# The rounded x in one packed tile, and x of the step before it in a second one that ScalarE copies

**Trace summary.** One profiled execution on the slowest core, in us unless ns is written; L12 is line 12 of the kernel. 1 busy time (PEld: TensorE's weight loads), 2 busy tenths in 40 slices (PEclk: granted clock), 3 DMA queues, 4 the chain that ended last, 5 costly groups with the idle time before them and its releaser, 6 DMA issues.

```text
span 720.4 us, 16864 instructions
## 1 busy us (share of the span) xinstructions
PE 682.1 (95%) x5382; PEld 545.1 (76%) x5382; DVE 635.5 (88%) x1554; ACT 337.6 (47%) x626; POOL 557.4 (77%) x635
## 2 busy tenths in 40 slices
PE   6789999999999999999999999999999999999673
PEld 4568878778787878878787887888787887778451
DVE  5867999899999999999999999999999999999843
ACT  7614535462554536354563545355453635453121
POOL 3764896979788896978789697978879697877923
PEclk9979999999999999999999999999999999999965
DMA  4302315242332515242341514333252424224231
GB/s 134 89 0 68 83 49 159 62 142 90 106 101 60 170 48 150 75 124 88 83 147 50 158 63 137 95 102 106 56 167 55 149 75 119 90 60 147 56 121 59
DMA packets 79390, 70.12 MB, mean 97 GB/s; under 512 B 40615, under 2 KB 66994, under 8 KB 79302
## 3 DMA queue, kind: packets, MB, share of 16 engines
q1 hardware_dynamic: 79158, 68.92, 32.3%
q10 hardware_dynamic: 144, 0.13, 0.1%
HBM read 60.60 MB, written 8.42 MB: 96 GB/s over the span
## 4 chain that ended last, share of the span: by engine, by line
PE 84%; DVE 5%; SPq 3%; issue 2%; POOL 2%; ACT 2%; DMA 1%; DVEq 0%; ACTq 0%; POOLq 0%
PE xbank L467 23%; PE vbank L467 21%; PE vbank L500 7%; PE vbank L673 7%; PE abank L467 6%; PE abank L692 4%; PE xbank L633 2%; PE abank L625 2%; PE abank L552 2%; PE abank L583 2%; PE abank L618 2%; PE abank L699 2%; POOL temporal L1129 2%; PE vbank L707 2%; PE abank L566 1%
## 5 line engine op out<-in xcount | busy, mean ns | idle before, releaser
L1129 POOL TENSOR_TENSOR temporal<-temporal,prod 128x480 f32<-128x480 f32 (+14 forms) x480 | 376.5, 784 | 118.9 <-DVE prod L1262 84.5
L467 PE MATMUL vbank<-mods,lagw 128*128 128x512 f32 (+8 forms) x864 | 223.1, 376 | 2.2 <-DVE blended L1396 1.6
L467 PEld LDWEIGHTS vbank<-mods,lagw 128*128 128x128 f32 x864 | 142.8, 193 | 17.2 <-DVE blended L1396 7.9
L1260 DVE TENSOR_TENSOR prod<-vbank,g 128x480 f32<-128x480 f32 (+7 forms) x256 | 135.7, 530 | 7.1 <-PE vbank L500 5.1
L1396 DVE TENSOR_TENSOR blended<-vbank,bw 128x512 f32<-128x512 f32 x192 | 119.7, 677 | 3.1 <-PE vbank L673 3.1
L467 PE MATMUL xbank<-xs,wg 128*128 128x512 f32 x360 | 96.2, 409 | 0.0
L500 PE MATMUL vbank<-mod,lagw_far 128*128 128x32 f32 (+6 forms) x448 | 92.2, 287 | 0.0
L500 PEld LDWEIGHTS vbank<-mod,lagw_far 128*128 128x128 f32 x448 | 82.2, 193 | 4.7
L467 PEld LDWEIGHTS xbank<-xs,wg 128*128 128x128 f32 x360 | 64.5, 189 | 18.0 <-issue 5.0
L909 ACT ACTIVATE gate<-abank,betc 128x512 f32<-128x512 f32 x30 | 20.5, 688 | 114.8 <-PE abank L618 114.8
L1152 POOL TENSOR_TENSOR rows<-y,rows 128x1024 f32<-128x1024 f32 x30 | 71.7, 2391 | 0.0
(11 more groups left out here) (146 smaller groups left out, 1121.7 us busy)
## 6 DMA issues: line engine op xcount, KB each, us to landing
rows<-table_with_beta SPq DMA_DIRECT2D x128, 192.0 KB, 3.2
w<-in_w SPq DMA_DIRECT2D x256, 64.0 KB, 2.6
xT<-in_xT SPq DMA_DIRECT2D x16, 512.0 KB, 3.9
xn<-in_x SPq DMA_DIRECT2D x16, 512.0 KB, 3.9
out_dram<-y SPq DMA_DIRECT2D x15, 512.0 KB, 4.1
blended<-in_wgT SPq DMA_DIRECT2D x1, 512.0 KB, 5.2
out_dram<-y SPq DMA_DIRECT2D x2, 256.0 KB, 2.2
blended<-in_wsT SPq DMA_DIRECT2D x1, 256.0 KB, 4.4
```

The lines of the kernel that those rows point to most:

```text
L467: last = pe.matmul(out, w(a), x(b), start=start and i == 0, stop=stop and i == 2)
L1129: pool.tensor_tensor(to, to, frm, ALU.add).then_inc(lags_added, 1)
L1260: last = dve.tensor_tensor(to[:, :, NI * j:HT], bank[:, :, NI * j:HT], g[s.par][:, e, :, 0:HT - NI * j], ALU.mult)
```

**Starting point.**

| what | value |
|---|---|
| time, median of 3 runs | 724.3 us (722.39 to 725.78) |
| profiled execution, its own time | 722.13 us |
| profiled execution, span | 720.4 us |
| granted TensorE clock, mean | 0.974 |
| TensorE busy | 682.1 us (95%) |
| VectorE busy | 635.5 us (88%) |
| ScalarE busy | 337.6 us (47%) |
| GpSimd busy | 557.4 us (77%) |
| share of the chain that ended last | TensorE 84%, VectorE 5%, ScalarE 2%, GpSimd 2% |
| ScalarE's rounding of x, 128x1024 | 16 times, 1063 ns each |
| gate and soma matmuls on the rounded x, 128x512 | 360 at 409 ns and 192 at 412 ns |
| matmuls on the packed parts of temporal, 128x512 | 180 at 409 ns |
| six of these in the chain of waits, at 320.26 us | 1.38 us |
| gate's table load on ScalarE, start in successive passes | 197.89, 239.17, 280.45 us |

**Task.**

```python
def causal_ema(b, tau_raw):
    alpha = jnp.exp(-jax.nn.softplus(tau_raw))
    # h[t] = alpha * h[t-1] + b[t]
ctx = causal_ema(x, tau_ctx)
gate_in = jnp.concatenate([x, ctx], axis=-1)
wg = jax.nn.sigmoid(jnp.einsum('btc,ec->bte', gate_in, Wg) + bg)
gated = x * wg
mod = 0.5 + sigmoid(gelu(x @ Wn1.T + bn1) @ Wn2.T + bn2)
traces = [causal_ema(gated * mod[..., d], tau_raws[d]) for d in range(128)]
temporal = jnp.einsum('dbtc,dc->btc', traces, softmax(blend, axis=0))
gate = sigmoid(temporal @ Wtemp.T + btemp)
soma = gelu(x @ Wsoma.T + bsoma)
x = x + layernorm((soma * gate) @ Wout.T)
# then an adapter: W1, relu, W2 chosen by each sequence's id, residual, layernorm
```

**Change tried.** The rounded x becomes a tile without gaps of 512 columns per part and half of the channels. A second packed tile, `x_prev`, holds x one step earlier, and its zero column is written once. ScalarE fills it by two copies in each pass: the high part right after the rounding, from x itself, and the low part, from the low part that GpSimd has written, between the hidden layer and the first squares. The gate's matmuls read `x_prev` where they read the tile with gaps one column earlier, and wait for a new semaphore.

```diff
-        xs = sb("xs", [P, 2, EH, SEQ, 1 + T], F32R)
+        xs = sb("xs", [P, 2, EH, TOK], F32R)
+        x_prev = sb("x_prev", [P, 2, EH, SEQ, T], F32R)
...
             def front_gate(s, e, part):
...
                 if part == 1:
+                    if e == 0:
+                        pe.wait_ge(x_prev_ready, 2 * (s.n + 2))
                     for k in range(EH):
-                        last = split_matmul(bank[:], lambda a: wg[:, a, 0, k, col], lambda a: xs[:, a, k, :, 0:T], False,
+                        last = split_matmul(bank[:], lambda a: wg[:, a, 0, k, col], lambda a: x_prev[:, a, k, :, :].rearrange("c b t -> c (b t)"), False,
                                             k == EH - 1)
...
                 for k in range(EH):
-                    split_matmul(bank[:], lambda a: wg[:, a, 1, k, col], lambda a: xs[:, a, k, :, 1:], k == 0, False)
+                    split_matmul(bank[:], lambda a: wg[:, a, 1, k, col], lambda a: xs[:, a, k, :], k == 0, False)
...
                     for k in range(EH):
-                        pe.matmul(bank[:], wg[:, a, 1, k, col], xs[:, b, k, :, 1:], start=(a + b + k == 0), stop=False)
+                        pe.matmul(bank[:], wg[:, a, 1, k, col], xs[:, b, k, :], start=(a + b + k == 0), stop=False)
+                    pe.wait_ge(x_prev_ready, 1 + b)
...
             def x_high(s):
 
                 act.wait_ge(xT_loaded, 16 * (s.n + 2))
-                act.activation(xs[:, 0, :, :, 1:], xT[:].rearrange("c k (b t) -> c k b t", b=SEQ), ACT.Copy).then_inc(xs_high, 1)
+                act.activation(xs[:, 0, :, :], xT[:], ACT.Copy).then_inc(xs_high, 1)
+                act.activation(x_prev[:, 0, :, :, 1:], xT[:].rearrange("c k (b t) -> c k b t", b=SEQ)[:, :, :, :T - 1], ACT.Copy)\
+                    .then_inc(x_prev_ready, 1)
+
+            def x_prev_low(s):
+
+                act.wait_ge(xs_low, s.n + 2)
+                act.activation(x_prev[:, 1, :, :, 1:], xs[:, 1, :, :].bitcast(F32).rearrange("c k (b t) -> c k b t", b=SEQ)[:, :, :, :T - 1],
+                               ACT.Copy).then_inc(x_prev_ready, 1)
...
                 front(front_hidden)
+                front(x_prev_low)
                 tail(out_squares, 0)
                 front(front_mod)
                 tail(out_squares, 1)
...
             act.activation(ws[:, 0, :, :], ws_raw, ACT.Copy).then_inc(act_const, 1)
+            x_prev_low(FILL)
             front_mod(FILL)
...
-                rest(xs[:, 1, :, :, 1:], xT[:].rearrange("c k (b t) -> c k b t", b=SEQ), xs[:, 0, :, :, 1:], xs_low)
+                rest(xs[:, 1, :, :], xT[:], xs[:, 0, :, :], xs_low)
```

More of the change, by code:

```diff
@@ L306, in build @@
         xs_low = sem("xs_low")
+        x_prev_ready = sem("x_prev_ready")
         mods_high = sem("mods_high")
@@ L476, in x_parts @@
             def x_parts(a, k):
-                return xs[:, a, k, :, 1:]
+                return xs[:, a, k, :]
             def lag_banks(s, e, j0, j1):
@@ L539, in first_gate @@
                     for k in range(EH):
-                        pe.matmul(bank[:], wg[:, a, 1, k, col], xs[:, b, k, :, 1:], start=(a + b + k == 0), stop=False)
+                        pe.matmul(bank[:], wg[:, a, 1, k, col], xs[:, b, k, :], start=(a + b + k == 0), stop=False)
+                    pe.wait_ge(x_prev_ready, 1 + b)
                     for k in range(EH):
-                        last = pe.matmul(bank[:], wg[:, a, 0, k, col], xs[:, b, k, :, 0:T], start=False,
+                        last = pe.matmul(bank[:], wg[:, a, 0, k, col], x_prev[:, b, k, :, :].rearrange("c b t -> c (b t)"), start=False,
                                          stop=(a == 1 and k == EH - 1))
@@ L1189, in _ @@
             for part in range(2):
-                pool.memset(xs[:, part, :, :, 0:1].bitcast(F32), 0.0).then_inc(pool_const, 1)
+                pool.memset(x_prev[:, part, :, :, 0:1].bitcast(F32), 0.0).then_inc(pool_const, 1)
             pool.memset(decay[:], 1.0).then_inc(pool_const, 1)
@@ L1534, in _ @@
             dve.wait_ge(xs_high, 1)
-            dve.tensor_tensor(xs[:, 1, :, :, 1:], xT[:].rearrange("c k (b t) -> c k b t", b=SEQ),
-                              xs[:, 0, :, :, 1:].bitcast(F32), ALU.subtract).then_inc(xs_low, 1)
+            dve.tensor_tensor(xs[:, 1, :, :], xT[:], xs[:, 0, :, :].bitcast(F32), ALU.subtract).then_inc(xs_low, 1)
             dve.wait_ge(act_const, ACT_GATE)
```

**Outcome.** Run time went up by 3.1%.

| | before | after |
|---|---|---|
| time, median | 723.35 us (722.29 to 725.78) | 746.14 us (743.52 to 747.68) |
| ratio | | 1.0309 (95% interval 1.0273 to 1.0345) |
| span of the profiled execution | 720.4 us | 745.8 us |
| granted TensorE clock, mean | 0.974 | 0.969 |
| TensorE busy, share | 682.1 us, 95% | 690.0 us, 93% |

The kernel became 22.8 us slower. In the profiled spans the difference is 25.4 us: 5.6 us before the first of these table loads, 17.9 us in the 14 periods (1.28 us each), and 1.9 us behind the last one.

The account below looks back on a forecast made before the run. The prediction took TensorE, busy 95% of the span, as the bound. It summed 0.9 + 0.5 - 0.2 to 1.2 to 1.3 us in each of 14 passes, 17 to 18 us, plus 1 us at the start: 743 us, range 734 to 750.

Parts of the forecast that it names:

- The small gain of the packed operand: Gate matmuls on TensorE: packing saves 5 to 6 ns each, 36 a pass, 0.2 us a pass, some 3 us in all.
- The high copy in front of the gate: ScalarE's copy after the rounding of x: 0.34 us of slack before the gate's table load, costing 0.5 us a pass.
- The low copy: ScalarE's second copy waits for GpSimd's rounding rest: squares start 1.7 us later, 0.9 us a pass left as cost.
- the slack: Between the end of VectorE's y and the gate matmuls that need it: about 0.6 to 0.9 us absorbed.
- the sum: Passes with both copies and a tail: 0.9 + 0.5 - 0.2 = 1.2 to 1.3 us in each of 14.
- The start: Start of the kernel: the first gate must wait for the second copy, costing 1 us.

**Why the prediction was right on the time and wrong on several of its terms.**

**The outcome and its main cause.** The kernel went from 723.35 to 746.14 us, where 743 us with a range of 734 to 750 was predicted. The main cause is the low part's copy in ScalarE's order, ahead of the squares of the first norm. It makes ScalarE wait for GpSimd's low part of x and then copies for 1.05 us, while VectorE already stands idle for the squares. With its wait it cost 19.7 us. Built up in steps of one edit, with the packed tiles in place: no copies 721.81 us; ScalarE's wait for GpSimd added, 731.89 us (+10.1); the copy behind it added, 741.51 us (+9.6); the high part's copy in front of the gate added, 746.14 us (+4.6, of which 1.4 us lie in the passes). In the periods of the passes the same steps read 41.21, 41.87, 42.50 and 42.60 us.

**The small gain of the packed operand: right in kind, about half as large.** The prediction took 0.2 us a pass from the chain, where twelve gate matmuls took 2.83 us on the tile with gaps. They take 2.77 us on the packed ones. With the packed tiles and no copies the period fell by 0.11 us, and the time was 721.81 us beside 724.52 us (ratio 0.9979, 0.9956 to 1.0002, so a gain is likely but not certain). The Trainium skill, Advanced Engine Details and Errata, section SBUF Cachelines, says that accesses that stay in one 16-byte line run at full speed. By that rule a run of 64 values with one gap could cost little, and the trace agrees: 236 ns a matmul against 231.

**The high copy in front of the gate: right in kind, too large.** The prediction put 0.5 us a pass on the mean slack of ScalarE's table load. Added to the packed tiles alone, the high copy costs 5.0 us (726.78 against 721.81) or 0.25 us a pass. In the changed kernel it costs 0.10 us a pass. This is a mean over unlike passes: ten of the 14 periods are as long as without the copy, within 0.04 us, and four are 0.2 to 0.5 us longer. They are the ones in which x arrives latest. There ScalarE waits 1.67 to 2.01 us for the DMA of x ahead of the rounding, in the others at most 1.49 us. Where x arrives earlier, the table load waits for TensorE in most passes even with the copy in front of it, and the copy is absorbed. Moved behind the gated soma, with nothing left out, the kernel took 741.51 us, with the period of the kernel without the copy.

**The low copy: the step that failed is the slack.** The prediction let the squares slip by 1.7 us and took off 0.6 to 0.9 us, the distance, in one pass of the trace before, from the end of VectorE's y (336.09 us) to the start of the gate matmuls, which it took to be waiting for it (336.76 to 337.00 us). VectorE's idle time grew as it said, by 1.76 us, from 0.73 to 2.49. But TensorE was stopped earlier, by another resource. After the squares, in VectorE's order, come the norm, then the blended states, which free the banks of the next lag products; in the changed kernel TensorE stands 0.86 us for them in one pass (its lag matmul at 349.60 us), before it reaches the gate matmuls. The slack to that point is small. In the changed kernel the gate matmuls still start 0.29 us behind the end of y, so the consumer that the prediction looked at never waited for it. In the kernel before, with nothing added but ScalarE's wait for GpSimd's low part, VectorE's idle time grew by 0.63 us and the period by 0.39: 728.50 us beside 723.46. So 0.24 us was absorbed. On the packed tiles the low copy with its wait raised VectorE's idle time by 1.75 us (0.73 to 2.48) and cost 1.29 us a pass (42.50 against 41.21), where the prediction had 0.9: 0.46 us was absorbed, and neither kernel gave the 0.6 to 0.9 us. Of the 1.29 us, 1.02 stand at this one place: in one pass, from the start of the twelve matmuls ahead of that lag product to the start of the lag product itself it takes 1.52 us with no copies and 2.54 us with the low one.

**A term that was left out.** The prediction kept GpSimd's subtraction at its old 2.19 us. On packed tiles it takes 2.38, and whoever waits for it waits 0.19 us longer. So the same wait, with no copy behind it, raised VectorE's idle time by 0.82 us on the packed tiles (0.73 to 1.55) and by 0.63 us on the tiles with gaps, and it cost 0.66 us a pass (10.1 us in all) on the one and 0.39 us (5.0 us) on the other. I repeated the error on the slack in an expectation: I thought that the wait alone, 0.6 to 0.9 us, would be absorbed, and it cost 10.1 us.

**Why the sum was right.** 1.29 for the low copy, 0.10 for the high copy and 0.11 back make 1.28 us, against 1.2 to 1.3 predicted. Two errors of 0.4 us, one in each direction, cancelled, and that was luck. The sum was no proof of its terms.

**The start: a miss of size, in part open.** The prediction gave it 1 us, for the first gate that must wait for the low copy. TensorE's wait is there, 1.83 us until 13.62 us. But the profiled changed kernel had lost 5.6 us at the first table load of the gate (79.47 against 73.86). The kernel with the high copy moved, which does the same work at the start, reached it at 74.59 us, 0.7 us late. What differs is the granted clock, of which 0.5 is TensorE's lower level (1.2 GHz) and 1.00 the upper one (2.4 GHz). From 10 to 15 and from 15 to 20 us it was 0.90 and 0.76 in the changed kernel and 1.00 in that one; from 10 to 15 us TensorE was busy 3.2 us in the changed kernel and 3.5 us in that one. From 40 to 60 us it was 0.71 against 0.83. Over the first 75 us the changed kernel had a mean of 0.86, and the kernel with the high copy left out had 0.89 and was late as well, at 78.27 us. The six other profiled kernels had 0.93 to 0.95 and reached the table load at 73.86 to 74.62 us, four of them with the first tile's copies in place. So 0.2 to 0.8 us goes with the copies, and the other 5 us are seen only together with more time at the lower level. Whether the change makes this likelier was not settled; there is one profile of each kernel. The 1.9 us that the changed kernel lost behind its last table load are open too: the kernel with the high copy moved lost none there (67.8 against 68.1 us).

**What to carry to other kernels.**

On an engine with a fixed order, a new instruction costs its duration and also its wait, and the wait can be half of the price: here 10.1 of 19.7 us. To find the slack behind a late signal, follow every stage that comes after it in the waiting engine's order, also the ones that only free a buffer, and take the nearest consumer of any of them, not the consumer of the value that was delayed. An engine that nobody waited for, as GpSimd's subtraction here, starts to count with all of its time once somebody does. And a mean slack hides which passes pay: look at the ones in which the data arrive last. A copy on an engine that is busy 47% of the time is free only at a place where that engine waits for something later anyway; and a layout that saves 5 ns a matmul pays for no copy of 1 us in each pass unless the copy stands there. Whether the low copy would have been free behind the squares was not tried.

**What the runs showed of the hardware.**

- GpSimd's fp32 subtraction of 128x1024 took 2190 ns (median) when it read and wrote the tile with a gap between its runs of 64 values, and 2377 to 2381 ns when all three operands were packed, in every kernel with the packed tiles. GpSimd's sums of 128x1024 into `rows`, whose runs of 256 values do not lie side by side, took 2391 ns (mean) in both kernels, so a layout with steps is not always the faster one. Whether the gaps or the tiles' places in memory make the difference was not tried.
- Packed 128x512 operands brought a matmul in the chain from 236 to 231 ns. The Trainium skill, TensorE: Matmul & The Clock Gate, section "Wait — 56ns, not 53.3ns?", gives 215.7 ns from start to start for 512 columns at the higher clock level; this fp32r chain does not reach it on packed operands either.
- ScalarE's Copy of 1008 or 1024 columns took 1.03 to 1.06 us, whether it wrote packed rows or rows with a gap (1059 against 1063 ns for the rounding).
